# A two-layer graph network: a fourth chunk in quarters, and a DRAM trip behind two more loads

## What was changed

`EARLY` goes from 3 to 4, so chunk 3 of row 0 is also loaded, split and multiplied in quarters. VectorE's first sum (chunks 0 and 1) stands ahead of chunk 3's splits and no longer behind them. In row 1, SyncE issues the DRAM trip of row 0's sums after the load of chunk 5 and no longer after that of chunk 3. The last quarter of chunk 3 uses the semaphore of its buffer.

```diff
-EARLY = 3
+EARLY = 4
...
                 def load_piece(q):
                     k, j = divmod(q, JB)
-                    sp.dma_start(half(raw, k, j, WIDE), adj_t[0, k, :, j, :]).then_inc(piece_loaded[q], 16)
+                    signal = raw_loaded[RAW - 1] if q == EARLY * JB - 1 else piece_loaded[q]
+                    sp.dma_start(half(raw, k, j, WIDE), adj_t[0, k, :, j, :]).then_inc(signal, 16)
...
                     load_chunk(1, 1, k)
-                    if k == RAW - 1:
+                    if k == RAW + 1:
                         return_degrees(0)
...
                 for q in range(EARLY * JB):
                     k, j = divmod(q, JB)
+                    if q == (EARLY - 1) * JB:
+                        add_degrees(0, 1)
                     if q > 0:
                         piece_ready(dve, piece_hi_ready, hi_ready, q)
...
-                split_x(3)
-                split_chunk(0, 3)
-                add_degrees(0, 1)
                 split_x(4)
                 split_chunk(0, 4)
```

More of the change, by code:

```diff
@@ L46 @@
 QUADS = P // SQUARE
-assert SPLIT <= EARLY < RAW and CH % RAW == 0 and CH % SPLIT == 0 and IB == JB
+assert SPLIT <= EARLY == RAW and CH % RAW == 0 and CH % SPLIT == 0 and IB == JB
 def same(g, n):
@@ L110, in graph_layers @@
         x_first_loaded = [sem(f"x_first_loaded{j}") for j in range(2)]
-        piece_loaded = [sem(f"piece_loaded{q}") for q in range(EARLY * JB)]
+        piece_loaded = [sem(f"piece_loaded{q}") for q in range(EARLY * JB - 1)]
         w_loaded = sem("w_loaded")
@@ L319, in split_chunk @@
                     if same(g, 0):
-                        act.wait_ge({3: raw_loaded[3], 4: more_loaded, 5: raw_loaded[0], 6: raw_loaded[1],
+                        act.wait_ge({4: more_loaded, 5: raw_loaded[0], 6: raw_loaded[1],
                                      7: raw_loaded[2]}[k], 16)
@@ L399, in _ @@
                         feat = nc.scalar.copy(feat_hi[:, q, :], rows[:, q, :])
-                    act.wait_ge(piece_loaded[q], 16)
+                    act.wait_ge(raw_loaded[RAW - 1] if q == EARLY * JB - 1 else piece_loaded[q], 16)
                     if k >= SPLIT and j == 0:
```

## The program it belongs to

```python
h = x @ W0.T + b0                         # layer 0
x = layernorm(x + adj @ h)
deg = adj.sum(axis=1)                     # layer 1
dis = (deg + 1e-8) ** -0.5
x = layernorm(x + (dis[:, None] * adj * dis[None, :] @ x) @ W1.T + b1)
```

## Where the time went without the edit

| what | value |
|---|---|
| time, median of 3 | 763.22 us (762.02 to 763.24) |
| profiled execution, its own time | 762.71 us |
| its span | 760.9 us |
| TensorE busy (PE) | 750.5 us, 99% |
| VectorE busy (DVE) | 535.4 us, 70% |
| ScalarE busy (ACT) | 386.4 us, 51% |
| DMA, mean over the span | 189 GB/s |
| load of a 1 MB chunk, issue to landing, median | 4.8 us |
| granted TensorE clock, 72 to 78 us | 1.00 |
| granted TensorE clock, 78 to 86 us | 0.79 |

### Its profile

How to read it: one execution, slowest core, us unless ns; L and a number is a source line. 1 busy time by engine, 2 the same in 40 slices (tenths; PEclk the granted TensorE clock), 3 DMA queues, 4 the chain that set the end, 5 groups by cost and what they waited for, 6 DMA issues and landing times.

```text
span 760.9 us, 9592 instructions
## 1 busy us (share of the span) xinstructions
PE 750.5 (99%) x3487; PEld 627.4 (82%) x3487; DVE 535.4 (70%) x480; ACT 386.4 (51%) x568; POOL 0.2 (0%) x4
## 2 busy tenths in 40 slices
PE   8999899999999999999999999999999999999997
PEld 6788788888888888888888888888888888888886
DVE  6899898888898888998899643645545445454545
ACT  6542836455364544635479354543645535454462
POOL 0000000000000000000000000000000000000000
PEclk9999999999999999999999999999999999999999
DMA  8934545645454454444557546455454644555420
GB/s 318 384 112 167 225 164 224 211 161 180 155 214 181 166 201 172 180 166 184 202 177 257 189 161 240 166 201 214 165 193 170 239 171 172 186 207 207 166 90 29
DMA packets 31781, 143.95 MB, mean 189 GB/s; under 512 B 8336, under 2 KB 12816, under 8 KB 15760
## 3 DMA queue, kind: packets, MB, share of 16 engines
q1 hardware_dynamic: 31472, 143.41, 51.9%
q10 hardware_dynamic: 288, 0.26, 0.1%
HBM read 139.40 MB, written 4.26 MB: 189 GB/s over the span
## 4 chain that ended last, share of the span: by engine, by line
PE 89%; DMA 4%; DVE 4%; SPq 1%; issue 1%; ACT 1%
PE gathered L765 83%; PE lin L794 5%; DMA raw<-adj_t 3%; DVE deg_acc L500 1%; ACT adj_hi L328 1%; DVE adj_lo L486 1%; PE gathered L867 1%; SPq L250 1%; DVE deg_acc L495 1%; DVE feat_lo L666 0%; SPq L217 0%; SPq L254 0%; DMA deg_turned<-deg_quad 0%; DVE deg_acc L506 0%; DVE stats L717 0%
## 5 line engine op out<-in xcount | busy, mean ns | idle before, releaser
L486 DVE TENSOR_TENSOR adj_lo<-raw,adj_hi 128x2048 fp32r<-128x2048 f32 x124 | 284.0, 2291 | 171.2 <-ACT adj_hi L328 170.9
L328 ACT CAST adj_hi<-raw 128x2048 fp32r<-128x2048 f32 x124 | 237.2, 1913 | 263.5 <-PE gathered L765 223.0
L765 PE MATMUL gathered<-adj_hi,feat_hi 128*128 128x512 f32 x1016 | 254.1, 391 | 3.8 <-ACT adj_hi L328 3.3
L765 PE MATMUL gathered<-adj_hi,feat_lo 128*128 128x512 f32 x1016 | 253.4, 390 | 0.0
L765 PE MATMUL gathered<-adj_lo,feat_hi 128*128 128x512 f32 x1016 | 252.6, 389 | 0.0
L765 PEld LDWEIGHTS gathered<-adj_hi,feat_hi 128*128 128x128 f32 x1016 | 189.7, 188 | 44.5 <-ACT adj_hi L328 4.6
L765 PEld LDWEIGHTS gathered<-adj_hi,feat_lo 128*128 128x128 f32 x1016 | 191.5, 189 | 40.1 <-DVE feat_lo L646 0.2
L765 PEld LDWEIGHTS gathered<-adj_lo,feat_hi 128*128 128x128 f32 x1016 | 190.6, 188 | 40.0 <-DVE adj_lo L652 0.5
L500 DVE TENSOR_TENSOR deg_acc<-deg_acc,raw 128x2048 f32<-128x2048 f32 x47 | 107.3, 2284 | 0.0
L335 ACT CAST gath_hi<-gathered 128x1024 fp32r (+1 forms) x15 | 15.2, 1016 | 82.4 <-PE gathered L765 82.4
L535 DVE TENSOR_TENSOR gath_lo<-gathered,gath_hi 128x1024 fp32r<-128x1024 f32 x15 | 18.1, 1209 | 33.8 <-ACT gath_hi L335 33.8
(11 more groups left out here) (68 smaller groups left out, 236.5 us busy)
## 6 DMA issues: line engine op xcount, KB each, us to landing
raw<-adj_t SPq DMA_DIRECT2D x124, 1024.0 KB, 4.8
rows<-x SPq DMA_DIRECT2D x7, 512.0 KB, 9.7
out<-done SPq DMA_DIRECT2D x7, 512.0 KB, 3.5
raw<-adj_t SPq DMA_DIRECT2D x12, 256.0 KB, 7.3
raw_more<-adj_t SPq DMA_DIRECT2D x1, 1024.0 KB, 14.5
done<-w_t SPq DMA_DIRECT2D x1, 512.0 KB, 16.3
deg_four<-deg_turned SPq DMA_DIRECT2D x32, 2.0 KB, 1.7
out<-done SPq DMA_DIRECT2D x3, 128.0 KB, 1.7
```

Of the source, the lines that this page charges most:

```text
L328: nc.scalar.copy(adj_hi[:, k % SPLIT, :], raw_of(g, k)).then_inc(hi_ready, 1)
L486: nc.vector.tensor_tensor(adj_lo[:, k % SPLIT, :], raw_of(g, k), adj_hi[:, k % SPLIT, :].bitcast(F32), ALU.subtract).then_inc(lo_ready, 1)
L765: return nc.tensor.matmul(half(gathered, parity, h, WIDE), half(feat, k * JB + j, h, P), half(adjacency, k % SPLIT, j, WIDE), start=start, ...
```

## Timing with the edit

Change in run time: +0.18%.

| | before | after |
|---|---|---|
| time, median (executions side by side on one chip) | 762.86 us | 764.16 us |
| ratio after to before, 95% interval | | 1.0018 (1.0012 to 1.0024) |
| profiled execution, its own time | 762.71 us | 763.06 us |
| its span | 760.9 us | 761.3 us |

A forecast was written before the change was run, and what follows sets the result against it. The prediction took TensorE, busy 99% of the span, to bound the kernel. Row 0 wins 0.7 us, row 1 exchanges a wait of 3.3 us for 3.5, and the 0.7 remains: 762.7 us, range 759.8 to 765.0.

The forecast's parts named there:

- 0.7 us won in row 0: Row 0, chunks 3 and 5: quarters cast earlier and chunk 5's load started about 5 us sooner win 0.7 us.
- a wait of 3.3 us exchanged for one of 3.5: Row 1, chunk 4: TensorE's wait for the late load goes, but it waits 3.5 us for the low part.
- the mechanism at chunk 4: Row 1: store lands near 75, sums return near 78, VectorE makes the low part by 82.1, TensorE waits 3.5 us.
- strongest way to a gain: Row 1's trip: the small transfer passes queued loads; the wait and the clock's fall (1.9 us) go, giving 757.5 us.

The follow-up runs named there:

- one load ahead: The change with the DRAM trip issued behind chunk 4's load, so chunk 5's load leaves behind the trip: 761.60 us, ratio 0.9981 against the kernel before.

## Looking back

### Why the prediction was wrong

The forecast was 762.7 us, a little faster: 0.7 us won in row 0, and in row 1 a wait of 3.3 us exchanged for one of 3.5. The time was 764.2 us, 1.3 us slower than before.

**The main cause of the slowdown is the moved DRAM trip, through VectorE.** With the trip alone moved, the kernel took 764.16 us, as with the whole change; with the trip put back and the rest kept, 762.85 against 763.07 us. Behind two 1 MB loads in one queue, the store of the sums is done 6.6 us after its issue and not 1.4. VectorE, which works in the order of its program, stands 5.8 us in front of the returned sums. Before, it stood 3.9 us in the same stretch for another reason, chunk 4's late cast. Its lateness reaches TensorE twice: through chunk 4's low part, and through the remainder of row 1's sums that row 2's linear needs.

The single executions bear out that VectorE, and no longer TensorE's clock, then sets the time. In the kernel before, the eight executions with a mean clock of 0.994 took 764.3 us on average and the nine with 0.998 or more 762.2. With the trip alone moved, the five with 0.995 or 0.996 took 764.2, the three with 0.997 took 764.0 and the three with 0.998 or 0.999 took 764.1.

**Right: the mechanism at chunk 4.** The forecast had the store land near 75 us, the sums return near 78, the low part ready at 82.1, and a wait of 3.5 us; the trace has 75.2, 78.4, 82.4 and 3.42. The wait itself came out partly by luck: the low part was 0.3 us later than forecast, and TensorE asked for it at 79.05 and not 78.6, because row 0 had not given it the time. The 3.3 us that the forecast set against it is more than the 3.09 us of the trace of before; by the traces, the exchange was 3.09 for 3.42. The forecast's strongest way to a gain, that the small store passes the loads in the queue, did not come true: with none, one and two loads ahead it took 1.4, 4.3 and 6.6 us. The Trainium skill ("DMA: Bandwidth & Descriptors", Queues, rings and completion order) has each DMA engine consume the descriptors of one queue in the order of the ring, and does not promise that completions come in that order; these three numbers agree with the first, and in none of these runs did the small store land early. No run put the store on another queue, so it stays open how much of its delay is the order of the queue and how much the loads' traffic.

**Wrong, first: the 0.7 us won in row 0.** The forecast let chunk 5's load land sooner because it left 5 us sooner. It left 5.7 us sooner (21.97 against 27.71), and was cast 0.28 us sooner (32.20 against 32.48). Its way took 10.2 us and no longer 4.7, among the other loads under way: from 16 to 32 us the change moved 407 to 409 GB/s, at a DMA share of 1.03 to 1.04. Before, the transfers had a gap (145 and 213 GB/s in the two microseconds from 28 us); the change fills it, but that brought chunk 5 only 0.28 us. What TensorE gained at chunk 3 it waited for at chunk 5, 0.39 us in the traced execution of the change and 0.61 with the quarters kept and the trip put back. At chunk 5 these two are 0.28 and 0.12 us ahead of before, not 0.7; and with the trip put back no gain is seen in the time (ratio 1.0002, 0.9991 to 1.0012, which is 0.7 us won to 0.9 lost).

**Wrong, second: the sum stopped at TensorE's wait for chunk 4.** It took the exchange of 3.3 for 3.5 us as the whole price and did not follow VectorE beyond it. VectorE has 34.4 us of work between row 1's first sum and the remainder that row 2's linear needs, and its idle time stands on top. Before, it had that remainder ready 1.2 us ahead of TensorE. The change adds 1.9 us of idle time, which is more than this slack and the 0.45 us by which TensorE itself is late together, and TensorE starts row 2's linear late. From the end of row 1's first sum to the end of that linear the change takes 43.55 us, the trip moved alone 43.54, before 42.80: 0.75 us more, against 0.2 in the forecast. Of the 0.75, 0.45 is TensorE's own lateness at the linear (0.33 of it the longer wait at chunk 4), and the last 0.3 is the remainder that VectorE has not ready.

So of the 1.8 us between forecast and result, 0.7 is the gain in row 0, if none of it came, and 0.55 (0.75 less 0.2) is row 1. The remaining half microsecond stays open: one traced execution of each kernel does not show it, and the interval of the trip moved alone (0.4 to 1.9 us) holds 0.75, but that of the whole change (0.9 to 1.8) does not.

**The counter-test.** With VectorE reading row 0's sums from its own buffer at once, which leaves out their turn through DRAM, and with all transfers left where the change has them, the kernel took 760.37 us. VectorE's wait for the trip is worth 3.8 us of the change's time. Not all 5.8 us come back. In the trace the same trip also holds SyncE, and chunk 6's load and then ScalarE's roots are late (1.74 us of VectorE's time); that this is the rest of the price is argued from the trace and not tested.

### What to carry to other kernels

When a wait of the bounding engine is moved to another engine, follow that engine's whole queue to the next place where the two meet: busy time plus idle time there, against the slack, gives the price, and a like wait at the first meeting proves nothing. Count the loads issued ahead of a small transfer that something waits for: here its store took 1.4, 4.3 and 6.6 us behind none, one and two, and one load ahead gave 761.6 us where two gave 764.2. And do not take an earlier issue for an earlier landing: here a load issued 5.7 us sooner, into transfers that ran at 407 to 409 GB/s, was used 0.28 us sooner.

### What the runs showed of the hardware that was not expected

Whether the clock falls after a wait. After the 3.42 us wait of the change the granted clock went to 0.50, the lower level (1.2 GHz), 0.6 us after TensorE had gone on; after the 1.01 us wait with one load ahead of the trip it stayed at 1.00. The other traces are alike: it fell after waits of 3.09, 3.57 and 3.79 us at chunk 4 (1.2 us after TensorE had gone on in the kernel before), and stayed at 1.00 after waits of 1.27, 1.80 and 2.26 us at row 2's linear, each in one traced execution. In six of 35 executions of the kernel before the mean clock is 1.00; how long TensorE waited in them is not on record. Stretches of the timeline: window, length, busy time and instructions of PE, PEld, DVE, ACT and POOL, granted clock, share of DMA, GB/s. The change, where TensorE goes on at 82.47:

```profile
83.00:84.00 1.00, 1.00 (x4) 0.78 (x3) 1.00 (x1) 1.00 (x1) 0.00 (x0) 0.52 0.07 16
84.00:85.00 1.00, 1.00 (x4) 0.81 (x3) 1.00 (x3) 0.43 (x1) 0.00 (x0) 0.50 0.00 0
85.00:86.00 1.00, 1.00 (x4) 0.72 (x3) 1.00 (x5) 0.23 (x1) 0.00 (x0) 0.50 0.17 33
86.00:87.00 1.00, 1.00 (x5) 0.82 (x4) 1.00 (x2) 0.94 (x6) 0.00 (x0) 0.77 0.74 270
```

One load ahead of the trip, where it goes on at 80.84:

```profile
82.00:84.00 2.00, 2.00 (x10) 1.35 (x9) 2.00 (x4) 1.94 (x7) 0.00 (x0) 1.00 0.40 131
84.00:86.00 2.00, 2.00 (x10) 1.64 (x9) 2.00 (x3) 2.00 (x5) 0.00 (x0) 1.00 0.77 254
```

The full clock did not turn into time one for one: TensorE came earlier to row 2's linear and stood there 1.27 us for VectorE.
